# Order of the SyncE loads around the first stage boundary of a two-layer graph network

## What was changed

SyncE asks for the edge columns of unit 1 right behind those of unit 0, ahead of the window stores. The source rows of units 1 to 3 are asked for at the head of the edge stage, once `mtab` is stored, ahead of the edge columns of units 2 and 3. A helper issues the row loads; the part for units 4 to 10 stays where it was. GpSimd loads its number of rounds ahead of its wait for `mtab` instead of behind it.

```diff
--- before.py
+++ after.py
@@ -244,6 +244,13 @@
     sp.dma_start(s.ea[u][:, :, :, :].rearrange("p q c e -> p (q c e)"), a["ea128"][:, k * (QUADS * 4 * P):(k + 1) * (QUADS * 4 * P)]).then_inc(s.ea_in[u], 16)
 
 
+def load_rows(sp, s, src_d, j):
+    rows = src_d.rearrange("(k s e) -> s k e", s=SUBS, e=SUB * P)
+    k1, k2 = SROW_PARTS[j], slice(SROW_PARTS[j].start, min(SROW_PARTS[j].stop, WIDE))
+    sp.dma_start(s.srows[:, k1, :], rows[0:1, k1, :].to_broadcast([NP, k1.stop - k1.start, SUB * P])).then_inc(s.srows_in[j], 16)
+    sp.dma_start(s.srows2[:, k2, :], rows[1:2, k2, 0:2 * P].to_broadcast([NP, k2.stop - k2.start, 2 * P])).then_inc(s.srows_in[j], 16)
+
+
 def stage_nodes0(nc, a, s, mtab, lo_d, lo_i_d, span_d, node_d, src_d, dst_d):
 
     with ExitStack() as ctx:
@@ -317,7 +324,8 @@
             sp.dma_start(s.w2s[:, :], a["w2"]).then_inc(weights_in, 16)
             sp.dma_start(vec[:, :, :].rearrange("p a d -> p (a d)"), a["vecs0"].to_broadcast([NP, len(VECS0) * D])).then_inc(vec_in, 16)
             sp.dma_start(s.w[:, :], a["w_pc"]).then_inc(edge_in, 16)
-            load_edges(sp, a, s, 0, 0)
+            for k in range(2):
+                load_edges(sp, a, s, k, k)
             sp.wait_ge(win_ready, 1)
             sp.dma_start(lo_d.rearrange("(g a) -> g a", a=C4), lo[:, :]).then_inc(win_out, 16)
             sp.dma_start(lo_i_d.rearrange("(g a) -> g a", a=C4), lo_i[:, :]).then_inc(win_out, 16)
@@ -330,12 +338,7 @@
             sp.dma_start(spans[:, :], span_d.rearrange("(o c) -> o c", o=1)).then_inc(win_in, 16)
             sp.dma_start(s.lo_i[:, :], lo_i_d.rearrange("(o c) -> o c", o=1)).then_inc(win_in, 16)
             sp.wait_ge(src_out, 32)
-            srow = src_d.rearrange("(k s e) -> s k e", s=SUBS, e=SUB * P)[0:1, :, :]
-            srow2 = src_d.rearrange("(k s e) -> s k e", s=SUBS, e=SUB * P)[1:2, :, 0:2 * P]
-            for j, ks in enumerate(SROW_PARTS[:2]):
-                sp.dma_start(s.srows[:, ks, :], srow[:, ks, :].to_broadcast([NP, ks.stop - ks.start, SUB * P])).then_inc(s.srows_in[j], 16)
-                sp.dma_start(s.srows2[:, ks, :], srow2[:, ks, :].to_broadcast([NP, ks.stop - ks.start, 2 * P])).then_inc(s.srows_in[j], 16)
-            load_edges(sp, a, s, 1, 1)
+            load_rows(sp, s, src_d, 0)
             sp.wait_ge(nodes_ready, 1)
             for par in range(2):
                 sp.dma_start(node_d[par].rearrange("(g k w) -> g k w", k=2, w=WIN), s.nodes[:, par:C4:2, :]).then_inc(s.node_out, 16)
@@ -525,14 +528,10 @@
         @block.sync
         def _(sp):
             sp.wait_ge(s.m_out, 16)
+            load_rows(sp, s, src_d, 1)
             for k in range(2, 4):
                 load_edges(sp, a, s, k, k)
-            ks = SROW_PARTS[2]
-            sp.dma_start(s.srows[:, ks, :], src_d.rearrange("(k s e) -> s k e", s=SUBS, e=SUB * P)[0:1, ks, :].to_broadcast([NP, ks.stop - ks.start, SUB * P]))\
-              .then_inc(s.srows_in[2], 16)
-            k2 = slice(ks.start, WIDE)
-            sp.dma_start(s.srows2[:, k2, :], src_d.rearrange("(k s e) -> s k e", s=SUBS, e=SUB * P)[1:2, k2, 0:2 * P].to_broadcast([NP, k2.stop - k2.start, 2 * P]))\
-              .then_inc(s.srows_in[2], 16)
+            load_rows(sp, s, src_d, 2)
             sp.wait_ge(s.node_out, 32)
             sp.dma_start(s.node[0:PC, :, 0:NPC], node_d[:, 0:HC].rearrange("f (q j) -> q f j", j=NPC)).then_inc(s.node_in, 16)
             for f in range(2):
@@ -560,9 +559,10 @@
             for p in range(2):
                 nc.gpsimd.memset(hid[p][:, :, KI:], 0.0).then_inc(ones_ready, 1)
                 nc.gpsimd.memset(hid[p][:, :, KH:KI], 1.0).then_inc(ones_ready, 1)
+            times = rounds(pl)
             pl.wait_ge(s.m_out, 16)
             pl.sem_inc(waited, 1)
-            with pl.Fori(0, rounds(pl)) as r:
+            with pl.Fori(0, times) as r:
                 pl.wait_ge(bt_done, r * (UNITS * QUADS) + 2 * QUADS)
                 pl.sem_inc(waited, 1)
                 for k in range(UNITS):
```

## The computation

```python
h  = relu(layernorm(x))                                   # [500, 256]
xn = relu(bn_in(h))
M  = relu(bn_msg(xn @ w1 + b1))                           # node messages [500, 64]
msg  = M[src]                                             # [16500, 64]
kern = relu(edge_attr_128 @ kw1 + kb1) @ kw2 + kb2        # [16500, 65*64]
kern = kern.reshape(-1, 65, 64)
msg  = einsum("ejk,ek->ej", kern[:, 1:], msg) + kern[:, 0]
upd  = segment_sum(msg * edge_weight[:, None], dst, 500)
x    = x + bn_out(relu(bn_upd(upd)) @ w2 + b2)
# second layer: attention over the edges with edge_attr_64, softmax over all edges per head
```

## Where the time went without the edit

| | before |
|---|---|
| time, median of 3 runs | 457.4 us (456.0 to 457.61) |
| the profiled execution | 455.98 us, span 454.2 us |
| granted TensorE clock, mean | 0.889 |
| TensorE matmuls busy | 349.6 us (77%) |
| VectorE busy | 330.5 us (73%) |
| GpSimd busy | 247.0 us (54%) |
| queue of SyncE's and other plain loads (q1) | 32.25 MB, 23.4% of 16 engines |
| queue of the indirect gathers (q0) | 13.97 MB, 12.2% |

### One profiled run, no edit

One profiled execution on the slowest core, in us unless ns is written; L12 is line 12 of the kernel. 1 busy time (PEld: TensorE's weight loads), 2 busy tenths in 40 slices (PEclk: granted clock), 3 DMA queues, 4 the chain that ended last, 5 costly groups with the idle time before them and its releaser, 6 DMA issues. The chain is left out here.

```text
span 454.2 us, 8462 instructions
## 1 busy us (share of the span) xinstructions
PE 349.6 (77%) x2399; PEld 262.5 (58%) x2399; DVE 330.5 (73%) x585; ACT 86.4 (19%) x159; POOL 247.0 (54%) x279
## 2 busy tenths in 40 slices
PE   0408985998999947559999889995057999999975
PEld 0205764877777826459878777883034555555545
DVE  2837744687414056448999999997689999999961
ACT  1111421444212111001111111110122232222220
POOL 1344777677775020062777777777048676767500
PEclk9965967999899985859999999999559999999995
DMA  6256587435142031363666666664100000000001
GB/s 157 90 149 216 139 230 235 152 93 163 25 162 22 1 104 35 99 206 86 183 192 183 195 189 197 193 190 100 16 12 4 14 18 15 14 14 14 14 9 45
DMA packets 31165, 47.41 MB, mean 104 GB/s; under 512 B 12190, under 2 KB 19371, under 8 KB 31016
## 3 DMA queue, kind: packets, MB, share of 16 engines
q1 hardware_dynamic: 22734, 32.25, 23.4%
q0 software_dynamic: 6592, 13.97, 12.2%
q10 hardware_dynamic: 1818, 0.94, 0.8%
HBM read 44.21 MB, written 2.93 MB: 104 GB/s over the span
## 5 line engine op out<-in xcount | busy, mean ns | idle before, releaser
L1075 POOL DMA_INDIRECT qg<-qtab,idx x88 | 86.4, 982 | 64.4 <-ACT idx L1088 28.0
L574 POOL DMA_INDIRECT mg<-mtab,src_i x74 | 79.2, 1071 | 30.5 <-issue 25.9
L1415 DVE TENSOR_SCALAR oh<-iota_n,src_f 128x500 fp32r<-128x500 f32 x135 | 87.2, 698 | 0.0
L1274 POOL TENSOR_TENSOR Z<-aparts,maskv 128x256 fp32r x88 | 67.6, 789 | 34.9 <-PE psum L1361 25.7
L1361 PE MATMUL psum<-oh,Z 128*128 128x500 f32 x264 | 72.0, 410 | 12.3 <-DVE Z L1274 12.3
L1361 PEld LDWEIGHTS psum<-oh,Z 128*128 128x128 f32 x264 | 47.3, 192 | 44.8 <-DVE oh L1415 33.1
L1123 PE MATMUL psum<-kwe,st 128*128 128x256 f32 x264 | 62.6, 385 | 8.3 <-DMA st<-in_ea 6.5
L789 DVE TENSOR_TENSOR X<-hid,maskw 128x792 f32<-128x792 f32 x33 | 31.6, 981 | 42.1 <-ACT hid L725 28.2
L1123 PEld LDWEIGHTS psum<-kwe,st 128*128 128x128 f32 x264 | 48.1, 190 | 20.2 <-DVE st L1145 10.4
L1111 PE MATMUL psum<-QT,ohT 125*128 125x256 f32 x352 | 48.1, 297 | 10.2 <-DVE ohT L1152 10.2
L1111 PEld LDWEIGHTS psum<-QT,ohT 125*128 125x128 f32 x352 | 45.9, 199 | 11.2 <-DVE ohT L1152 10.7
(11 more groups left out here) (181 smaller groups left out, 346.7 us busy)
## 6 DMA issues: line engine op xcount, KB each, us to landing
ea<-in_ea SPq DMA_DIRECT2D x13, 768.0 KB, 16.4
rows<-dst_d SPq DMA_DIRECT2D x33, 128.0 KB, 3.1
st<-in_ea SPq DMA_DIRECT2D x33, 128.0 KB, 3.6
Tbd<-in_Tbd SPq DMA_DIRECT2D x1, 2176.0 KB
srows<-src_d SPq DMA_DIRECT2D x1, 1750.0 KB
qg<-qtab,idx POOLq DMA_INDIRECT x88
vwin<-vtab SPq DMA_DIRECT2D x44, 32.0 KB
vec<-in_vecs SPq DMA_DIRECT2D x2, 625.0 KB
```

Source lines behind the costliest of these rows:

```text
L574: pl.indirect_dma_start(mg[k % 2][:, q * 4 + c, :], None, mtab, bass.IndirectOffsetOnAxis(s.src_i[:, at:at + 1], 0))\
L1075: pl.indirect_dma_start(qg[v][:, c, :], None, qtab, bass.IndirectOffsetOnAxis(idx[p][:, at:at + 1], 0))\
L1274: return eng.tensor_tensor(Z[u][:, c, :, :].rearrange("p k (f w h) -> p (k f) w h", f=PAIRS, h=2), weights.unsqueeze(2).to_broadcast([P, H ...
L1415: nc.vector.tensor_scalar(oh[u][:, c, :], s.iota_n[:, :], s.src_f[:, ds(g * AV + c, 1)], None, ALU.is_equal).then_inc(oh_ready, 1)
```

## A guess before measuring

The tail of the DMA stream, unit 4's edge columns, was taken to bound TensorE: 7.5 us earlier start against about 7.8 us of rows, near zero, less 1.5 us: 457.4 - 1.5 = 455.9 us, range 451.5 to 459.5 (8 in 10).

## Timing with the edit

New time over old: 1.0102, so slower.

| | before | after |
|---|---|---|
| time, median (4 runs each, same chip) | 456.72 us | 460.84 us (459.11 to 465.5) |
| ratio to before, 95% interval | 1 | 1.0102 (1.0057 to 1.0147) |
| the profiled execution | 455.98 us, span 454.2 us | 459.11 us, span 457.3 us |
| mean granted TensorE clock | 0.889 | 0.908 |
| node stage: SyncE's wait for the window stores | 6.4 us | 9.5 us |

The change makes the kernel 1.0% slower. The node stage did what was forecast of it: the timeline of the changed kernel, 0 to 45 us, which answers to the earlier trace rows, has the node stores at once and VectorE last, at 29.19 us.

A forecast was written before the change was run, and what follows sets the result against it.

The forecast's parts named there:

- SyncE holds the node stage open until 32.1 us, and the change lets it end 2 to 3 us earlier: Node stage: stuck column request and node stores go; window stores wait 2 to 3 us more; VectorE ends last, at 29 to 30.
- SyncE's next requests leave 7.5 us earlier, the first gather 6 to 7: Start of edge stage: message table's store lands sooner, SyncE's requests leave at 29.7 against 37.3 us, GpSimd's gather 6 to 7 earlier.
- Starting TensorE sooner only lengthens its wait for unit 4's columns: Edge stage: TensorE's 3.14 us wait at 76.71 us grows if it starts 2 to 3 us sooner, unless the stream is sooner.
- The rows in front cost the stream about 7.8 us, a balance near zero: Long DMA stream: starts 7.5 us earlier but carries rows of units 1 to 3, which held the queue about 7.8 us.
- Idle DMA time filled, and earlier gathers, should leave 0 to 3 us: Edge stage: gain left after the stream's near-zero balance, 0 to 3 us, taken as 1.5.
- The strongest way to the slower side, 461 us, through window stores held back by 6 us: Node stage: VectorE ends at 33, stream starts at 33.5, unit 4's columns land some 4 us later; slower had chance 0.19.

## Looking back

### Why the prediction was wrong, and where it was right

The main cause: the source rows of units 1 to 3 were put in front of the DMA stream that ends in the edge columns of unit 4. They lengthen it by 10.8 us (39.35 to 50.13), the stream starts only 7.52 us earlier, and TensorE, which waits for its end, is 3.26 us later there; the execution whose trace this is took 3.1 us longer (459.11 against 455.98), the medians 4.1. With these rows loaded only later, in a quiet stretch, and all else kept, the ratio went from 1.0102 to 0.9779 (units 1 to 3 compared with unit 0's rows there, the same work on every engine). That kernel also lacks a second wait of TensorE, 4.61 us at 48.82 us, for the one-hot of unit 1, which needs these rows; in the changed kernel the wait for unit 4's columns comes later and hides it.

- **SyncE holds the node stage open until 32.1 us, and the change lets it end 2 to 3 us earlier.** Right. VectorE ended last, at 29.19 us, 2.9 us before SyncE's old end, and the edge stage's first matmul came 3.4 us sooner (31.66 against 35.08 us); the window stores were waited for 3.1 us longer, where 2 to 3 had been expected.
- **SyncE's next requests leave 7.5 us earlier, the first gather 6 to 7.** Right: 7.52 and 7.8 us. The message table's store, issued at 25.84 us, had landed by 29.8 instead of 37.3.
- **Starting TensorE sooner only lengthens its wait for unit 4's columns.** Right, and the deciding reading: 3.14 us became 8.04.
- **The rows in front cost the stream about 7.8 us, a balance near zero.** This step failed, and the forecast (455.9 us, 451.5 to 459.5) with it. The 7.76 us were the time for which SyncE's request for unit 1's columns was stuck in the queue. That is the time until the queue took the request, not until the rows had passed. The DMA view of the kernel before, 20 to 40 us in slices of 0.5 us, has the columns at 9 tenths from 30.5 us, and behind them 3 to 4 tenths again from 34.0: 0.38 MB more up to 37.4 us, nearly all in packets under 2 KB, more than the table's 125 KB.

```profile
DMA  1243322232323333333339699999433333339588
GB/s 45 64 150 107 82 37 29 45 74 102 117 102 123 139 123 123 123 119 129 120 120 252 194 300 283 266 248 215 94 98 108 115 112 119 147 135 238 148 223 332
```

The rows themselves cost 10.8 to 11.4 us: that is the stream's length with them against that without them (50.13 against 39.35 us in the kernel before and 38.7 with the rows left out), and loaded alone they took about 11 us. With 11 to 11.4 instead of 7.8 the same sum reads 3.5 to 3.9 us later; the trace has 3.26.
- **"Idle DMA time filled, and earlier gathers, should leave 0 to 3 us."** They left none. The earlier gathers were held up by TensorE's sums, which were late twice, for the one-hot of unit 1 and for unit 4's columns: GpSimd's waits for them rose from 4.7 to 14.3 us. That unit 1 would wait for the moved rows is a term that the sum did not have.
- **The strongest way to the slower side, 461 us, through window stores held back by 6 us.** The time came out there (460.84), the mechanism did not: the window stores took 3.1 us more, and undoing the early columns left the kernel at 1.0082.

Why do 1.1 MB take 11 us, when edge columns pass at up to 422 GB/s? While the rows pass alone the DMA engines are busy 2 to 3 tenths at 95 to 128 GB/s. The Trainium skill, "DMA: Bandwidth & Descriptors", section "Why a DMA increments its semaphore by 16 and not by 1", says that a load issued by SyncE runs on the largest number of engines, up to 16, that divides the outermost dimension of both its source and its destination (dimensions of size 1 left out). By that rule 125 partitions give 5 of 16 engines and 128 give 16; the trace agrees with it (3 tenths for the row loads, 9 for the columns), though no run changed the number of partitions.

The two halves of the change are far from equal. With the rows back in the node stage and the early columns and the early count kept, the kernel took 458.64 us against 458.63 before (0.9995): nothing measurable. With the rows late and the columns in their old place it stood at 1.0082. GpSimd's early reading of its count stayed in every variant of the changed kernel and was not tried alone; its first gather came 1.8 us behind the first request after the table's store instead of 2.1.

And the idea isn't worthless. With 2176 KB that nobody needs yet (the load of `Tbd`) moved behind unit 4's columns, the changed kernel took 452.34 us (0.9865), while the same move in the kernel before gave nothing (0.9991). There TensorE had a lead of 6.8 us at unit 7 and lost it by unit 9: 1.9 us in longer waits for GpSimd's gathers, 5.0 us mostly in slower matmuls (granted clock 0.66 from 100 to 120 us, against 0.91). The changed kernel's gathers begin 7.8 us sooner; that this is why it keeps its gain is argued, not shown.

### What to carry to other kernels

The time for which a queue's issuer is stuck says when the queue took the next request, not how long the load ahead of it takes; price a load by the slices in which it passes. Look also for the first consumer of the load that is moved: here unit 1 waited for its rows. Before a load moves to the head of a stream, find the first engine that waits for the stream's tail, and add the whole load to that path. And two moves can be worth more together than the sum of each alone: here the change alone gave 1.0102 and the move of `Tbd` alone 0.9991, both together 0.9865. So a move that shows nothing is worth trying again once another bound has shifted.

### What the runs showed of the hardware

- Row loads to 125 partitions kept the DMA engines at 2 to 3 tenths and mostly 95 to 128 GB/s with nothing beside them; the columns to 128 partitions reached 9 tenths and up to 422 GB/s.
- Two loads of 768 KB passed at 354 to 422 GB/s at the head of a stream and at 221 to 252 GB/s behind row loads, with the engines 9 tenths busy in both. Of the packets from 36 to 47 us in the slower case 548 of 992 were under 2 KB, against 143 of 539 from 37.4 to 45 us in the faster; that this is the reason was not tried.
- A store of 125 KB on ScalarE's queue had landed 4.0 us after its request (25.84 to 29.8 us) beside the rows of one unit (83 GB/s in all from 23 to 30 us), and 12.2 us after it (25.08 to 37.3 us) beside the rows of four units and one unit's columns (156 GB/s in all).
- A request of SyncE's queue was stuck for 7.76 us behind row loads and was taken while their traffic still ran, to about 37.4 us, 7.4 us later.
